# Routing of the third sequence moved into the last projected tile, last features taken ahead of the squares, and table constants set in the projection

**Profile.** One profiled execution on the slowest core, in us unless ns is written; L12 is line 12 of the kernel. 1 busy time (PEld: TensorE's weight loads), 2 busy tenths in 40 slices (PEclk: granted clock), 3 DMA queues, 4 the chain that ended last, 5 costly groups with the idle time before them and its releaser, 6 DMA issues. The chain is left out here.

```text
span 2796.8 us, 34510 instructions
## 1 busy us (share of the span) xinstructions
PE 2447.9 (88%) x10120; PEld 1658.0 (59%) x10120; DVE 1768.8 (63%) x2615; ACT 1277.0 (46%) x2546; POOL 1100.4 (39%) x1112
## 2 busy tenths in 40 slices
PE   7999959999999996989999993779898757699889
PEld 5778835455545453857888882534445216588767
DVE  4230229999999994675555654589898967211133
ACT  3323029999999993235555553722222113211121
POOL 0112035666666653562000003188898973111110
PEclk9999979999999997989999996889999988899989
DMA  5254335556555545667667656344454544100022
GB/s 174 83 149 151 98 101 162 165 163 175 163 165 166 165 140 169 213 210 255 227 227 233 228 171 196 135 182 148 149 180 151 175 121 159 53 23 23 19 94 68
DMA packets 287526, 421.45 MB, mean 151 GB/s; under 512 B 37816, under 2 KB 120776, under 8 KB 287408
## 3 DMA queue, kind: packets, MB, share of 16 engines
q1 hardware_dynamic: 252656, 369.16, 42.0%
q10 hardware_dynamic: 28704, 33.08, 3.5%
q0 software_dynamic: 6048, 17.75, 1.9%
HBM read 304.11 MB, written 115.82 MB: 150 GB/s over the span
## 5 line engine op out<-in xcount | busy, mean ns | idle before, releaser
L1028 ACT ACTIVATE attn_probs<-attn_ps_score,attn_nmax 128x512 f32<-128x512 f32 x512 | 342.7, 674 | 2.6 <-DVE attn_nmax L1102 2.6
L2581 PE MATMUL scan_ps_o<-scan_qs,scan_sel 128*128 128x512 f32 x512 | 265.8, 637 | 83.3 <-DVE scan_qs L2525 81.9
L2543 DVE TENSOR_TENSOR_SCAN scan_st<-scan_ps_dec,scan_kv 128x512 f32<-128x512 f32 x256 | 306.2, 1211 | 10.0 <-POOL scan_kv L2495 9.9
L936 PE MATMUL attn_ps_score<-attn_KK,attn_X 64*128 64x512 f32 x512 | 215.4, 466 | 20.9 <-ACT attn_probs L1028 20.4
L2581 PEld LDWEIGHTS scan_ps_o<-scan_qs,scan_sel 128*128 128x128 f32 x512 | 89.6, 194 | 231.1 <-DVE scan_qs L2525 151.5
L1116 DVE SCALAR_TENSOR_TENSOR attn_mixed<-attn_probs,attn_cf,attn_mixed 128x512 f32<-128x512 f32 x256 | 194.3, 759 | 9.1
L1091 DVE TENSOR_REDUCE attn_raw<-attn_ps_score 128x2 f32<-128x1024 f32 x128 | 156.4, 1222 | 41.7 <-PE attn_ps_score L936 40.7
L936 PE MATMUL attn_ps_score<-attn_KL,attn_X 64*128 64x512 f32 x512 | 173.1, 422 | 0.0
L2495 POOL TENSOR_TENSOR scan_kv<-scan_vb,gla_gk 128x512 f32<-128x512 f32 x128 | 160.6, 1276 | 12.4 <-DMA scan_vb<-gv 5.5
L2807 DVE SCALAR_TENSOR_TENSOR act<-up_ps_up,up_su,up_sil 128x512 f32 (+1 forms) x44 | 33.1, 751 | 203.3 <-ACT up_sil L2781 203.3
L86 POOL MEMSET head_ident<- 128x128 f32 x1 | 0.2, 203 | 409.7 <-POOLq L2929 409.7
(11 more groups left out here) (465 smaller groups left out, 6842.8 us busy)
## 6 DMA issues: line engine op xcount, KB each, us to landing
scan_vb<-gv SPq DMA_DIRECT2D x256, 256.0 KB
moe_raw<-in_L_ffn_gating SPq DMA_DIRECT2D x92, 512.0 KB
rows_x<-attn_zeros SPq DMA_DIRECT2D x32, 1024.0 KB, 13.6
attn_spread<-rows SPq DMA_DIRECT2D x64, 384.0 KB
moe_raw<-in_L_ffn_linear SPq DMA_DIRECT2D x46, 512.0 KB, 4.5
moe_xb<-rows_x SPq DMA_DIRECT2D x23, 512.0 KB, 4.9
rows_y<-moe_y ACTq DMA_DIRECT2D x23, 512.0 KB, 6.3
sg<-proj_tile SPq DMA_DIRECT2D x32, 256.0 KB, 2.0
```

Of the source, the lines that this page charges most:

```text
L936: last = nc.tensor.matmul(ps_score[n][:, j, :], weights, y[p][half, :], start=(r == 0), stop=(r == len(terms) - 1))
L1028: nc.scalar.activation(probs[b][:, at_j, :], ps_score[n][:, j, :], ACT.Exp, bias=nmax[b][:, at_j:at_j + 1], accum_out=Z[b][:, at_j:at_j + ...
L2543: V.tensor_tensor_scan(st[r][:, :], ps_dec[n % 2][:, :], kv[r][:, :], 0.0, ALU.mult, ALU.add).then_inc(st_ready, 1)
L2581: nc.tensor.matmul(ps_o[w][:, :], sel[:, P - GPH - GPH * d:2 * P - GPH - GPH * d], qs[i % RING][:, :], start=(d == 0), stop=(d == HALF - 1 ...
```

**Old kernel.**

| | us |
|---|---|
| time, median of 3 | 2786.86 (2780.97 to 2786.99) |
| the profiled execution, own time | 2798.54 |
| its span in the trace | 2796.8 |
| PE busy | 2447.9 (88%) |
| DVE busy | 1768.8 (63%) |
| ACT busy | 1277.0 (46%) |
| POOL busy | 1100.4 (39%) |
| mean granted TensorE clock | 0.937 of full |

**Reference program.**

```python
x = x + ga * attn(h) # ends in ... @ Wo, the output projection
h = layernorm(x) * (1 + cb) + sb
# _L0_ffn_ref(h): each token goes to 2 of 8 experts
var = mean(square(h), axis=-1)
logits = (h * rsqrt(var + 1e-6) * F ** -0.5 * router_scale) @ router_logits
probs = softmax(logits)
_, choices = approx_max_k(logits, k=2)
xs = h[tokens sorted by expert]
gate_out = ragged_dot(xs, w_gate, tokens_per_expert)
y = ragged_dot(gelu(gate_out[0]) * gate_out[1], linear, tokens_per_expert)
out = sum over the 2 choices of y[row of the token] * weight
```

**Patch.** The count of the third sequence (b = B - 2) is put into the last tile's matmuls, after its fifth of eight chunks, and its choice and places ahead of VectorE's wait for that tile. ScalarE takes the last sequence's features right after the first modulation row, ahead of the second row and the third sequence's squares. GpSimd scatters two more tiles ahead of the last scaling. The constants of the expert table (upto, block_no, room) are set with the projection's routing constants, in buffers kept over both functions.

```diff
-            N_ROUTE = 5 + E
+            N_ROUTE = 7 + E + MOST + NBLK
...
-                pool.wait_ge(route_const, 3 + E)
+                for j in range(MOST):
+                    nc.gpsimd.memset(s["upto"][:, j:j + 1], float(BLK * j) if j else -1.0).then_inc(route_const, 1)
+                for n in range(NBLK):
+                    nc.gpsimd.memset(s["block_no"][:, n:n + 1], float(n)).then_inc(route_const, 1)
+                nc.gpsimd.memset(s["room"][:, 0:E - 1], float(B * T)).then_inc(route_const, 1)
+                nc.gpsimd.memset(s["room"][:, E - 1:E], BEYOND).then_inc(route_const, 1)
+                pool.wait_ge(route_const, N_ROUTE - 2)
...
-                for n in range(NT - SCATTER_BEHIND, NT - 2 * TT):
+                for n in range(NT - SCATTER_BEHIND, NT - TT - 2):
                     scatter(n)
                 scale(B - 1)
-                for n in range(NT - 2 * TT, NT - TT):
+                for n in range(NT - TT - 2, NT - TT):
                     scatter(n)
...
+                    if h is not None and n == NT - 1 and c == KC // 2:
+                        count(B - 2)
                 last.then_inc(mm_done, 1)
...
             turn(B - 1)
             if h is not None:
-                count(B - 2)
                 logits(B - 1)
                 count(B - 1)
...
             if h is not None:
-                for k in two:
-                    modulation(k)
-                squares(B - 2)
+                modulation(0)
             take(B - 1)
             if h is not None:
+                modulation(1)
+                squares(B - 2)
                 router(B - 1)
                 squares(B - 1)
...
+                if h is not None and n == NT - 1:
+                    choice(B - 2)
+                    places(B - 2)
                 dve.wait_ge(mm_done, n + 1)
...
-                    if h is not None and b:
+                    if h is not None and 0 < b < B - 1:
                         choice(b - 1)
...
-            if h is not None:
-                places(B - 2)
             after(B - 1)
...
-            for j in range(MOST):
-                nc.gpsimd.memset(upto[:, j:j + 1], float(BLK * j) if j else -1.0).then_inc(table_const, 1)
-            for n in range(NBLK):
-                nc.gpsimd.memset(block_no[:, n:n + 1], float(n)).then_inc(table_const, 1)
-            nc.gpsimd.memset(room[:, 0:E - 1], float(B * T)).then_inc(table_const, 1)
-            nc.gpsimd.memset(room[:, E - 1:E], BEYOND).then_inc(table_const, 1)
             for n in range(NT - TT, NT):
                 scatter_rows(nc, s, n)
...
-            dve.wait_ge(table_const, MOST + NBLK + 2)
```

More of the change, by code:

```diff
@@ L37 @@
 NBLK = (2 * B * T + E * (BLK - 1)) // BLK
+MOST = B * T // BLK
 GH, DK, GV, LR = 16, 16, 32, 16
@@ L1636, in expert_mixture @@
         AHEAD, XRING, CHUNKS, OF_UP = 2, 4, 6, 4
-        MOST = B * T // BLK
         h = s["h"]
@@ L1652, in expert_mixture @@
         chosen, first_e, second_e = s["chosen"], s["first_e"], s["second_e"]
-        upto = m.sb("upto", [P, MOST])
+        upto, room, block_no = s["upto"], s["room"], s["block_no"]
         over = m.sb("over", [P, E, MOST])
         many, blocks, skip, shift = (m.sb(n, [P, E]) for n in ("many", "blocks", "skip", "shift"))
-        room = m.sb("room", [P, E])
         end = [m.sb(f"end{p}", [P, E]) for p in two]
-        block_no, block_e, start = (m.sb(n, [P, NBLK]) for n in ("block_no", "block_e", "start"))
+        block_e, start = (m.sb(n, [P, NBLK]) for n in ("block_e", "start"))
         past = m.sb("past", [P, NBLK, E])
@@ L1670, in expert_mixture @@
         ps_x, ps_a = m.ps("ps_x"), m.ps("ps_a")
-        c_in, const_ready, table_const, chain, exp_in, exp_done, std_in, std_done = (m.sem(n) for n in (
-            "c_in", "const_ready", "table_const", "chain", "exp_in", "exp_done", "std_in", "std_done"))
+        c_in, const_ready, chain, exp_in, exp_done, std_in, std_done = (m.sem(n) for n in (
+            "c_in", "const_ready", "chain", "exp_in", "exp_done", "std_in", "std_done"))
         experts_ready, modT_in, gate_step, gate_made, gate_out, mod_done, mod_taken, mod_stored = (m.sem(n) for n in (
@@ L2960, in build @@
         keep(early, "ssq", [P, B * TT])
+        for n, wide in (("upto", MOST), ("block_no", NBLK), ("room", E)):
+            keep(early, n, [P, wide])
         with ExitStack() as ctx:
```

**Effect.** Run time stayed within half a per cent, down by 0.27%.

| | before | after |
|---|---|---|
| median of 20 runs, us | 2784.76 (2777.24 to 2796.07) | 2779.26 (2766.49 to 2788.86) |
| ratio, 95% interval | | 0.9973 (0.9961 to 0.9986) |
| span of the profiled execution, us | 2796.8 | 2764.7 |
| mean granted clock | 0.937 | 0.946 |

The change makes the kernel faster by 0.27%, about 7.5 us (0.0027 x 2784.76; the interval gives 3.9 to 10.9; the two medians alone differ by 5.5 us). The spans of the two traces differ by far more, 32.1 us: the trace of before is of an execution slower (2798.54 us) than any of the 20 runs, that of after of the fastest of its 20 (2766.49 us). Of the 32.1 us, 19.4 have arisen before the last projected tile begins, where the change adds nothing but the table's memsets on GpSimd. So the traces are compared here within the stretch of the change, from the first matmul of the last tile (1209.56 us before, 1190.14 us after).

The account below looks back on a forecast made before the run. It took the projection's end to be set by the last sequence's chain: features, logits, choice, count, places, barrier. Gains of 3.0 us (features) + 0.8 us (memsets) = 3.8 us off 2786.86 us gave 2783 us, range 2778 to 2789.

Parts of the forecast that it names:

- The third sequence's routing "was not on the chain": End of the first output projection: choice and places move into VectorE's 6.44 us idle time, with no gain counted on the chain.
- The price of the count among the last tile's matmuls: Last projected tile: one short count in the middle of its matmuls was allowed a cost of 0.6 us.
- Last features taken 3.0 us earlier: After the last transposes: features taken ahead of squares and second modulation row let the logits start 3.0 us earlier.
- Logits of 7.00 us: Last router logits: kept at 7.00 us, at TensorE's half clock level, with room beside them for squares and modulation row.
- The barrier behind VectorE's end: End of the projection: the barrier follows the last sequence's places on the chain; no time of its own was counted.
- Table memsets ahead of the expert stage's scatters: Start of the expert stage: memsets hold up GpSimd's scatters 1.5 us; half, 0.8 us, counted as gain; idle time absorbs them in the projection.
- The way to slower: Middle of the last tile: count waits for choice, TensorE's clock halves, over 4 us lost, about 2790 us; slower 0.05.

**Why the prediction was too small.**

The prediction was a gain of 3.8 us (2783 us), with a chance of 0.84 for "within 0.3%"; measured were a ratio of 0.9973 (0.9961 to 0.9986) and 2779.26 us. The time lies in the range of 2778 to 2789 us and the direction is that of the sum, but the sum had about half of the gain: in the traces the stretch from the last projected tile to the second gate product of the expert stage became 7.7 us shorter.

**The main cause.** The end of the projection hung on two branches of almost equal length, and the change shortens both, so that the expert stage begins 5.6 us sooner. Both branches end at the barrier, where all engines wait for each other; an engine's drain is its last instruction there. One branch goes through VectorE: last features, logits, choice, count, places, ready 33.99 us after the last tile's first matmul. The other goes through GpSimd: the third sequence's rows, eight scatter issues, and GpSimd's drain, which ended at 35.1 us and was the last thing that the barrier waited for. Taking the features first, alone, brought VectorE's end from 33.99 to 29.33 us, and the expert stage still began at 35.64 us (35.41 before). Moving the third sequence's routing into the last tile alone, with two more tiles scattered ahead of the last scaling, brought GpSimd's drain to 30.3 us, and the stage began at 35.90 us, now behind VectorE (some 34.9 us without a wait of 1.0 us that only that run had). The full change, with both, let it begin at 29.81 us. With the full change but the two tiles scattered behind the scaling as before, it began at 33.58 us, at the end of GpSimd's drain.

Step by step:

- *The third sequence's routing "was not on the chain", and the order of the scatters had no term in the sum.* This step failed. The routing was not on VectorE's chain, but GpSimd's last scatters hung on its rows, and GpSimd ended last. Without moving it the gain from the features would have been lost; 3.8 us of the 5.6 at the stage's begin hang on the two tiles scattered earlier alone.
- *The price of the count among the last tile's matmuls, forecast 0.6 us.* About right. That tile took 0.8 us longer than in the trace of before, but 0.3 us of this belong to that trace: up to the modulation rows the tile took 6.99 us there and 7.26 and 7.28 us in two other traces without the count, 7.78 to 7.82 us in the three with it.
- *Last features taken 3.0 us earlier, once ScalarE takes them ahead of the squares.* Mis-sized only slightly: 2.35 us, as ScalarE starts 1.0 us after the transposes do, not 0.6 us, and the tile ahead is 0.8 us longer, not 0.6.
- *Logits of 7.00 us, left as they were in the sum.* This step failed, and it is the largest term that was missed: they took 4.98 us. They had been slow because TensorE stood almost idle ahead of them: 0.63 us busy in 4.90 us, then the lower clock level (0.50 granted, that is 1.2 GHz). Shortening that wait to 1.8 us gave 0.73 on the mean, so that the earlier features paid twice, 2.3 us in the start and 2.0 us in the length. The kernel before with useless matmuls in that wait had the same logits in 4.14 us, with nothing else changed. The other traces fall in line: 4.83 and 4.87 us in the two more with a short wait, 6.99 us in the one more with a long one. The Trainium skill says in "TensorE: Matmul & The Clock Gate", Part 1, that "the default state is throttled, and activity releases the throttle"; these traces agree, with 7.00 us at 0.50 and 4.14 us at 0.88 for one set of matmuls.
- *The barrier behind VectorE's end.* Left out of the sum: before, it came 1.1 us after VectorE's end (1243.6 against 1244.65), because of GpSimd; after, VectorE sets it.
- *Table memsets ahead of the expert stage's scatters, worth half of their 1.5 us, 0.8 us.* The size was right and the reasoning not. From the stage's first matmul to its first scatter the time went from 1.5 to 0.6 us, so only 0.9 us were to be had, and the load of the first rows was issued 0.6 to 0.8 us sooner after the stage's begin than in the four traces that kept the memsets there (16.7 to 16.9 us there, 16.1 us in the two without): most of it arrived. No run moved the memsets alone. In the projection, as forecast, they cost nothing that shows: from its first matmul to its last tile it took 111.9 and 112.0 us in the two traces with them, 112.0 to 119.6 us in the four without.
- *The way to slower*, that the count waits for the third sequence's choice in the middle of the last tile and TensorE's clock falls, didn't come: in the trace after the change the choice was through at 1195.17 us, the count started at 1195.24, and the matmuls around it ran on at their rate. That was close, with 0.07 to 0.08 us between the two in all three traces that have this move; the forecast had worked out no such margin, so that it held was in part luck.

In us: 2.3 (features) + 2.0 (logits' clock) + 0.2 (behind them) + 1.1 (barrier) = 5.6 at the expert stage's begin, and 0.8 from there to the first gate matmul, put down to the memsets, 6.4 in all. The last 1.3 us of the 7.7 are no merit of the change: the first gate product took 5.26 us in the trace of before, all at the lower clock level (0.50), and 3.9 to 4.0 us in the other five traces, three of them of kernels that begin that stage as late as before. Against those three the changed kernel is 6.8 to 6.9 us ahead, within the interval of the runs. The Trainium skill says in the same Part 1, of a kernel's start, that the number of slow matmuls is "run-variable"; in this stretch it differs as well, with all twelve matmuls of that product at 0.63 us or more in the trace of before and five in each of the others, which are traces of different kernels.

Of the 19.4 us between the two traces ahead of the change, 12 to 14 us are no work of the change: two kernels that are as before up to the last tile (one with only ScalarE's order changed behind it, one with only useless matmuls added behind it) began that tile at 1195.59 and 1197.37 us, against 1209.56 in the trace of before. What the remaining 5 to 7 us are is not settled.

**What to carry to other kernels.**

A barrier has as many chains as engines: before pricing a move, list when each engine's drain ends, for a chain that is shortened by 4.7 us is worth nothing when another engine ends as late, and work "off the chain" may be what that engine waits for. Where TensorE waits several microseconds ahead of small matmuls, count the wait twice: once for itself and once for the clock at which the matmuls behind it run. Where single runs differ by more than the effect, measure from one landmark in the trace to another, and look at a third trace before a difference in clock is credited to the change.

**What the hardware showed that I had not expected.**

GpSimd's drain ended 3.10 to 3.17 us after its last indirect DMA instruction had ended, in all six traces (before: 1241.55 to 1244.65). So that engine is held at a barrier for 3 us longer than its row of instructions shows. At the end of the second block's projection, where GpSimd's last instruction is a plain subtraction, its drain ended only 0.7 to 0.8 us behind that, in the same six traces, and VectorE's drain here ended within 0.1 us of its last instruction (1243.55 and 1243.6 us before). So the long tail goes with the indirect DMAs; what the drain waits for, no run here shows. The Trainium skill says in "Perfetto Trace Analysis", DMA Instruction — SWDGE (GPSIMD), that the profiled end of such an instruction is the end of descriptor generation, not of the data's movement. These traces show a drain that lasts beyond that end, but not that it waits for the data.

Between two such issues in a row GpSimd needed nothing of the kind: they followed each other about every 1.28 us, and the expert stage's eight end with the next memset starting at once (1230.52 us after the change).
